# Expert outputs added up in DRAM, second-layer weights loaded in quarters, 16-bit turning of score maxima

### What is the reference?

```python
def xattn(query, context, mask):            # query = layernorm(x), 32 x 112 x 256; context 32 x 375 x 256
    q, k, v = split(query @ Wq.T + bq), split(context @ Wk.T + bk), split(context @ Wv.T + bv)
    scores = einsum('bhqd,bhkd->bhqk', q, k) / 4
    scores = where(mask == 0, -1e10, scores)
    return merge(softmax(scores) @ v) @ Wo.T + bo

def ffn(hidden_states):                     # hidden_states = layernorm(x)
    flat = hidden_states.reshape(-1, h)
    logits = flat @ router_w.T + router_b
    topk_vals, topk_idx = top_k(logits, 2)
    topk_w = softmax(topk_vals, axis=-1)
    out = zeros_like(flat)
    for e in range(8):
        cw = sum(where(topk_idx == e, topk_w, 0.0), axis=-1)
        y = gelu(flat @ w1[e].T + b1[e], approximate=False)
        y = y @ w2[e].T + b2[e]
        out = out + y * cw[:, None]
    return layernorm12(out.reshape(b, s, h) + hidden_states, ln_w, ln_b)

x = x + xattn(layernorm(x), ctx_1024, ctx_1024, mask)
x = x + ffn(layernorm(x))
```

### Which lines change?

In the first block the maxima are kept as 16-bit floats, already divided by 2^15, in a tile with zeroed columns, and turned by a product with a 16-bit identity matrix in place of a float transposition. The running count per expert is no longer added by TensorE (products with a single row `one`) but by VectorE. Each token's list entry now holds its row number and the difference of its two chosen logits. The normed rows are stored twice, in `rows` and in `total`. Some pieces change their place in the order of a step.

In the second block the loads of the second layer's weights are issued after the first two tiles' gathers have landed, a quarter (two experts) at a time, and TensorE waits for the quarter that it needs. The routing weights are worked out per list place; ScalarE multiplies each tile's output by them, and an indirect DMA adds the tile to `total`, each tile after the one before it has landed.

The third block loads only `total`. It does no sums of its own; GpSimd does all products with `ln_w`, a group at a time, and eight of the adds of `X`. The last two blocks share one set of semaphores with what is kept throughout, so none are cleared between them.

```diff
@@ -351,6 +352,7 @@
                 sp.wait_ge(loaded["x"], 16)
                 sp.wait_ge(n_made, i - 2)
                 sp.dma_start(row_tiles[i - 3], xn2[:, 1 - u, :]).then_inc(n_stored[1 - u], 16)
+                sp.dma_start(first_total[i - 3], xn2[:, 1 - u, :]).then_inc(n_stored[1 - u], 16)
...
-        nc.gpsimd.memset(one[:], 1.0).then_inc(spread_set, 1)
-        for k in range(2):
-            for n, base in enumerate((1, 1 + k * B * S)):
-                nc.gpsimd.iota(codes[:, n, :, k], pattern=[[S, B]], base=base, channel_multiplier=1).then_inc(spread_set, 1)
+        nc.gpsimd.iota(codes[:, :, 0], pattern=[[1, B]], base=1, channel_multiplier=B).then_inc(spread_set, 1)
+        nc.gpsimd.memset(prod[:, 2:4, 1, :], 0.0).then_inc(spread_set, 1)
 
         def root1(k):
...
+            pool.wait_ge(spread_set, 8)
             pool.wait_ge(placed_all, 32)
             pool.wait_ge(positioned, ready)
             if not isinstance(b, int) or b >= 2:
                 pool.wait_ge(spread[u], left)
-            nc.gpsimd.tensor_copy(slot[:, u, :], position[:]).then_inc(slotted, 1)
-            nc.gpsimd.tensor_copy(code[:, u], codes[:, :, b, :].rearrange("p n k -> p k n")).then_inc(slotted, 1)
+            nc.gpsimd.tensor_copy(slot[:, u, :], position[:, 0:2]).then_inc(slotted, 1)
+            nc.gpsimd.tensor_copy(code[:, u, :, 0], codes[:, b, :].to_broadcast([S, 2])).then_inc(slotted, 1)
+            for k in range(2):
+                nc.gpsimd.tensor_tensor(code[:, u, k, 1:2].bitcast(F32), position[:, 2 + k:3 + k], position[:, 3 - k:4 - k],
+                                        ALU.subtract).then_inc(slotted, 1)
             pool.wait_ge(placed_all, 32)
             pool.wait_ge(slotted, copied)
             for k in range(2):
...
-                nc.scalar.mul(neg_top[:, 1, :], bank["M1"][0:PAIRS // 2, 0:2 * S], -1.0 / TOP_UNIT).then_inc(top_out[1], 1)
+                nc.scalar.mul(neg_top[:, 1, :], bank["M1"][0:PAIRS // 2, 0:2 * S], -1.0).then_inc(top_out[1], 1)
+            if attend:
...
             dve.wait_ge(a_scored[h], made)
-            V.tensor_tensor_reduce(sa[h % NA][0:S, 0:T], sa[h % NA][0:S, 0:T], mask_add[:], 1.0, -3.0e38,
-                                   ALU.add, ALU.max, top[:, u, h:h + 1]).then_inc(a_top[h], 1)
+            V.tensor_tensor_reduce(sa[h % NA][0:S, 0:T], sa[h % NA][0:S, 0:T], mask_add[:], 1.0 / TOP_UNIT, -3.0e38,
+                                   ALU.add, ALU.max, top[:, u, 2 * h // H, h % 2, at:at + 1]).then_inc(a_top[h], 1)
...
@@ -772,16 +778,26 @@
                 V.tensor_scalar(newton[:, 1:2], newton[:, 0:1], first_root[:], -0.5, ALU.mult, ALU.mult).then_inc(refined, 1)
             if place:
                 dve.wait_ge(done["RK"], i - 4)
-                V.tensor_tensor(prod[:], pick[:], bank["RK"][0:S, 0:E].unsqueeze(1).to_broadcast([S, 2, E]),
+                reached(dve, counted, i - 5)
+                V.tensor_tensor(prod[:, 2:4, 0, :], pick[:], L[:, i - 5, :].unsqueeze(1).to_broadcast([S, 2, E]), ALU.mult)
+                V.tensor_tensor(prod[:, 0:2, 1, :], pick[:], run[:].unsqueeze(1).to_broadcast([S, 2, E]), ALU.mult)
+                V.tensor_tensor(prod[:, 0:2, 0, :], pick[:], bank["RK"][0:S, 0:E].unsqueeze(1).to_broadcast([S, 2, E]),
                                 ALU.mult).then_inc(prodded, 1)
...
+            if place:
+                dve.wait_ge(prodded, i - 4)
+                reached(dve, slotted, 4 * (i - 5))
+                V.tensor_reduce(position[:].unsqueeze(2), prod[:].rearrange("p k n e -> p k (n e)"), AX.X,
+                                ALU.add).then_inc(positioned, 1)
+                V.tensor_tensor(run[:], run[:], bank["RK"][0:S, E:2 * E], ALU.add).then_inc(counted, 1)
...
                 bank_free("M1", i)
                 for q in range(2):
-                    last = nc.tensor.transpose(bank["M1"][0:PAIRS // 2, q * S:(q + 1) * S],
-                                               top[:, w, 8 + q:16:2], ident[0:S, 0:S])
+                    last = MM(bank["M1"][0:TURNED, q * S:(q + 1) * S], top[:, w, 1, q, :], ident16[:],
+                              start=True, stop=True)
                 last.then_inc(done["M1"], 1)
             if project:
...
-                    out = bank["RK"][0:S, n * E:(n + 1) * E]
-                    MM(out, one[:], run[0:1, :], start=True, stop=False)
-                    last = MM(out, weights[:], both[:], start=False, stop=True)
+                    last = MM(bank["RK"][0:S, n * E:(n + 1) * E], weights[:], both[:], start=True, stop=True)
                 last.then_inc(done["RK"], 1)
+            if attend:
+                attend_scores(8)
             if find:
                 find_max(10, i, u)
-            if attend:
-                attend_scores(8)
...
+        sp.dma_start(b1[:], t["b1"]).then_inc(b1_in, 16)
+        for u in range(2):
+            sp.wait_ge(rows_in[u], 16 * SUB)
         for q in range(4):
+            if q > 0:
+                sp.wait_ge(w2_in, 32 * q)
             for n, name in enumerate(("w2h", "w2l")):
                 flat = keep[name][:].rearrange("p e f d -> p (e f d)").rearrange("p (q n) -> p q n", q=4)
                 sp.dma_start(flat[:, q, :], w2_halves[n].rearrange("p (q b) n -> q p (b n)", q=4)[q]).then_inc(w2_in, 16)
+            if q == 0:
+                sp.dma_start(b2[:].rearrange("p e d -> p (e d)"), t["b2"].to_broadcast([P, E * D])).then_inc(loaded, 16)
         sp.wait_ge(w2_in, 16 * 8)
 
...
             made = counted(i + 1)
-            pool.wait_ge(loaded, 32)
-            pool.wait_ge(y_out, made)
+            if not isinstance(i, int) or i >= 1:
+                added = counted(by_parity(i - 1, 1 - u))
+                pool.wait_ge(loaded, 16)
+                pool.wait_ge(y_stored[1 - u], added)
+            pool.wait_ge(loaded, 16)
+            pool.wait_ge(y_weighted, made)
             for s in range(SUB):
-                nc.gpsimd.indirect_dma_start(y, bass.IndirectOffsetOnAxis(ap=put_now[:, u, s:s + 1], axis=0),
-                                             ys[:, u, s, :], None).then_inc(y_stored[u], 16)
+                nc.gpsimd.indirect_dma_start(total, bass.IndirectOffsetOnAxis(ap=put_now[:, u, s:s + 1], axis=0),
+                                             ys[:, u, s, :], None, compute_op=ALU.add).then_inc(y_stored[u], 16)
 
         pool.wait_ge(found, 1)
         nc.gpsimd.indirect_dma_start(listed_raw[0:NB, :], None, places.rearrange("(n p) c -> n (p c)", p=P),
...
             if second:
                 e2 = pe.value_load(tile_expert[0:1, bass.ds(i - 1, 1)], min_val=0, max_val=E - 1)
+                if isinstance(i, int) and i <= 2:
+                    quarters = pe.to_reg((e2 >> 1) * 32 + 32)
...
-                        if isinstance(i, int) and i == 1:
-                            pe.wait_ge(w2_in, 16 * 8)
+                        if isinstance(i, int) and i <= 2:
+                            pe.wait_ge(w2_in, quarters)
...
+            if second:
+                if isinstance(i, int) and i == 1:
+                    act.wait_ge(weights_set, 1)
+                act.wait_ge(y_out, i)
+                for s in range(SUB):
+                    at = (i - 1) * SUB + s
+                    last = nc.scalar.mul(ys[:, 1 - u, s, :], ys[:, 1 - u, s, :],
+                                         weight[:, at:at + 1] if isinstance(i, int) else weight[:, bass.ds(at, 1)])
+                last.then_inc(y_weighted, 1)
 
...
-        V.tensor_copy(listed_f[0:NB], listed_raw[0:NB].rearrange("b (p c) -> b c p", c=2)).then_inc(split, 1)
+        raw = listed_raw[0:NB].rearrange("b (p c) -> b c p", c=2)
+        V.tensor_copy(listed_f[0:NB, 0, :], raw[:, 0, :])
+        V.tensor_copy(listed_f[0:NB, 1, :], raw[:, 1, :].bitcast(F32)).then_inc(split, 1)
         dve.wait_ge(sorted_in, 1)
-        tick(V.tensor_copy(take[:], hb[0][:, 0:NB]))
+        tick(V.tensor_copy(put[:], hb[0][:, 0:NB]))
+        tick(V.scalar_tensor_tensor(take[:], put[:], float(B * S), put[:], ALU.is_le, ALU.mult))
         V.tensor_copy(take_now[:].rearrange("p u s -> p (u s)"), take[:, 0:2 * SUB]).then_inc(take_set, 1)
-        V.tensor_copy(put[:], hb[1][:, 0:NB]).then_inc(listed, 1)
-
-        over = lambda a: a.to_broadcast([S, B, E])
-        for k in range(2):
-            tick(V.tensor_reduce(m[k][:], L[:], AX.X, ALU.max))
-            if k == 0:
-                tick(V.tensor_tensor(key[:], L[:], over(m[k][:]), ALU.is_equal))
-                tick(V.tensor_tensor(key[:], key[:], falling.unsqueeze(1).to_broadcast([S, B, E]), ALU.mult))
-                tick(V.tensor_reduce(first_at[:], key[:], AX.X, ALU.max))
-                tick(V.tensor_tensor(key[:], key[:], over(first_at[:]), ALU.is_equal))
-                tick(V.scalar_tensor_tensor(L[:], key[:], -3.0e38, L[:], ALU.mult, ALU.add))
-        V.tensor_tensor(m[1][:], m[1][:], m[0][:], ALU.subtract).then_inc(gap, 1)
+        V.tensor_copy(over[:], hb[1][:, 0:NB]).then_inc(listed, 1)
```

(145 more changed lines are left out.)

256 lines of the change are left out of this document (55 added, 201 removed).

### What does the profiler show before the change?

How to read it: one execution, slowest core, us unless ns; L and a number is a source line. 1 busy time by engine, 2 the same in 40 slices (tenths; PEclk the granted TensorE clock), 3 DMA queues, 4 the chain that set the end, 5 groups by cost and what they waited for, 6 DMA issues and landing times. The chain is left out here.

```text
span 1151.0 us, 34115 instructions
## 1 busy us (share of the span) xinstructions
PE 1007.9 (88%) x10726; PEld 826.2 (72%) x10727; DVE 800.5 (70%) x2624; ACT 549.9 (48%) x1241; POOL 541.3 (47%) x756
## 2 busy tenths in 40 slices
PE   2499999999999999999997139999999999999481
PEld 1267778778787787787875128888888888898350
DVE  5888888788888888888874146566565665655278
ACT  1266766677667767776663013233332323233152
POOL 4342465565655656656545323343433433332265
PEclk9799999999999999999998559999999999999686
DMA  9657677777676776766750081111111111120594
GB/s 239 171 153 184 168 180 183 167 176 171 180 178 170 177 184 178 177 171 177 171 125 19 7 360 42 52 48 43 55 41 50 50 41 55 46 46 29 134 275 126
DMA packets 133499, 149.62 MB, mean 130 GB/s; under 512 B 39408, under 2 KB 119114, under 8 KB 132296
## 3 DMA queue, kind: packets, MB, share of 16 engines
q1 hardware_dynamic: 124632, 130.48, 44.1%
q0 software_dynamic: 8816, 18.49, 5.4%
HBM read 94.10 MB, written 54.71 MB: 129 GB/s over the span
## 5 line engine op out<-in xcount | busy, mean ns | idle before, releaser
L681 DVE CUSTOM_DVE_ANT_0 sa<-sa,mask_add 112x375 f32<-112x375 f32 x512 | 281.2, 556 | 71.4 <-PE sa L919 64.7
L510 ACT ACTIVATE pt<-sb 125x448 f32<-125x448 f32 x384 | 205.7, 545 | 115.2 <-PE sb L938 113.4
L1353 ACT ACTIVATE g<-hb,b 128x256 f32<-128x256 f32 x280 | 117.3, 470 | 270.4 <-PE hb L1313 270.4
L919 PE MATMUL sa<-stack 96*112 96x375 f16 x512 | 164.7, 332 | 24.3 <-DMA stack<-spill 21.1
L1242 POOL DMA_INDIRECT y<-ys,put_now x70 | 74.4, 1063 | 225.1 <-DVE ys L1455 214.4
L1311 PE MATMUL hb<-xt,w1h 128*128 128x256 f16 x560 | 153.2, 274 | 1.7 <-DVE xt L1434 1.7
L1441 DVE CAST hh<-g 128x512 f16<-128x512 f32 x140 | 59.7, 427 | 135.3 <-ACT g L1353 135.1
L1313 PE MATMUL hb<-xt,w1l 128*128 128x256 f16 x560 | 153.3, 274 | 0.0
L1312 PE MATMUL hb<-xt,w1h 128*128 128x256 f16 x560 | 153.2, 274 | 0.0
L1328 PE MATMUL yb<-w2l,hh 128*128 x560 | 152.7, 273 | 0.0
L1327 PE MATMUL yb<-w2h,hh 128*128 x560 | 152.7, 273 | 0.0
(11 more groups left out here) (243 smaller groups left out, 2374.8 us busy)
## 6 DMA issues: line engine op xcount, KB each, us to landing
stack<-spill SPq DMA_DIRECT2D x192, 149.8 KB, 3.9
w_in<-in_w SPq DMA_DIRECT2D x32, 512.0 KB, 6.3
ct<-in_ctxT SPq DMA_DIRECT2D x32, 375.0 KB, 4.9
spill<-kh SPq DMA_DIRECT2D x64, 187.5 KB, 2.7
w_halves<-w_out SPq DMA_DIRECT2D x32, 256.0 KB, 2.7
spill<-qh SPq DMA_DIRECT2D x64, 112.0 KB, 3.0
y<-y SPq DMA_DIRECT2D x16, 448.0 KB, 11.2
spill<-kl SPq DMA_DIRECT2D x32, 187.5 KB, 3.1
```

The costliest lines, as they stand in the source:

```text
L510: nc.scalar.activation(pt[0:KC, n, :], sbk[n % NS][0:KC, 0:HG * S], ACT.Exp, scale=SCORE_SCALE).then_inc(b_exp[n], 1)
L681: V.tensor_tensor_reduce(sa[h % NA][0:S, 0:T], sa[h % NA][0:S, 0:T], mask_add[:], 1.0, -3.0e38, ALU.add, ALU.max, top[:, u, h:h + 1]).then ...
L919: MM(sa[h % NA][0:S, 0:T], stack[0:96, u, h // 2, T + q:T + q + S], stack[0:96, u, h // 2, 0:T], start=True, stop=True).then_inc(a_scored[ ...
```

### How fast was the old version?

| | |
|---|---|
| median of 3 runs | 1159.73 us (1158.34 to 1160.47) |
| profiled execution | 1153.04 us, span 1151.0 us |
| TensorE busy, whole span | 1007.9 us, 88% |
| TensorE busy, 50 to 560 us (attention loop) | 501.3 of 510 us |
| VectorE, ScalarE, GpSimd busy there | 426.6, 353.9, 289.0 us |
| last store of list entries begins | 650.3 us |
| second block's first instruction, its first row transposition | 660.3 us, 680.5 us |
| last product of the second block ends | 1070.5 us |
| third block's first load of `y` issued, last load landed | 1079.9 us, about 1115 us |
| DMA traffic while these loads run | about 275 GB/s |
| VectorE's last operation ends | 1146.0 us |
| a tile of the second block | about 10.9 us |

### Faster or slower?

Change in run time: +0.57%.

The changed kernel takes 1165.94 us (median of 12 runs, 1159.11 to 1179.73) and the kernel before 1158.82 us in the same rounds: ratio 1.0057, 95% interval 1.0033 to 1.0081 (the ratio leaves out two of the 12 runs, 1178.16 and 1179.73 us, in which the chip was in a slower state). It is slower by 0.6%; 1113 us was forecast. The profiled execution took 1162.17 us with a span of 1160.3 us (before 1151.0).

The account below looks back on a forecast made before the run. Three stages in sequence, so savings add: TensorE bounds the attention loop, GpSimd paces the last stage. 22 + 7 + 18 = 47 us, 1159.7 - 47 = 1113 us; range 1098 to 1130.

Parts of the forecast that it names:

- TensorE is 98% busy and almost never waits, so what is taken from it shortens the loop by 22 us: Attention loop: turns save 0.2 us, dropped single-row products 0.6 us; 0.8 us over some 28 full iterations, 22 us.
- extra row store, three small VectorE operations and a longer GpSimd pair lie beside the path: Attention loop: these additions lie beside TensorE's path, so no time was counted for them.
- the drain cancels: Drain of about five tiles: the added store, VectorE operations and GpSimd code roughly cancel what TensorE saves.
- 7 us at the start of the experts: Expert stage start: weights behind the gathers save 4 us from the list fetch and 3 from the first gather.
- the weights stay out of the way from there on: Expert stage: the first quarter of the weights, 2 MB, should land before the first layer is through.
- the longer hand-over is paid back by the dropped semaphore clear, net 0: Hand-over to the last stage: ScalarE's weighting and the adding scatter lengthen it by what the dropped clear gives back.
- 18 us from the last stage: Last stage: with one load GpSimd sets the pace, 37 us; end near 1133 instead of 1151, 18 us saved.
- The feared opposite: Expert tiles: adding scatters wait for each other beyond 10.9 us; at 15 us, 143 us added, 1256 us; slower 0.05.

### Why was the prediction wrong?

The main cause: in the attention loop TensorE, made 0.9 us a step faster, waits for the load of its operands `stack`, and the list-entry scatters, which the change moved ahead of that load, make it late. The part of the kernel up to the last scatter was forecast 22 us shorter and came out 10.9 us longer, which is 33 of the 56 us between forecast and measurement. With the small scatters and the sum ahead of them put back in their old place and all else changed, the kernel took 1162.86 us, ratio 0.9887 (0.9815 to 0.9959) to the kernel before; as changed it took 1232.66 us on the same chip, ratio 1.0546 (1.0448 to 1.0643), with 55.0 us of waits for the operands instead of 18.9. With the scatters taken out altogether (and with them the routed sums and part of the work behind the loop) the ratio was 0.9586 (0.9501 to 0.9670). In the first measurement of the change, ratio 1.0057, it is the same wait at a smaller size: 17.1 us against 1.8 before.

- Step "TensorE is 98% busy and almost never waits, so what is taken from it shortens the loop by 22 us": this failed. The work left, 0.91 us a step (0.8 had been forecast), but from step 2 to step 28 the loop took 462.8 us instead of 463.1. An engine's busy share says what bounds the loop now, not how near the next bound is. The chain of keys stored to DRAM, loaded back and used is that bound. Without any scatter a step took 17.2 us, with 12.3 us of waits for the load over the loop, where the kernel before has 17.74 and TensorE alone would allow 16.7 to 16.9. So, as an estimate from these figures (on different chips), only some 0.5 of the 0.9 us were to be had. With the savings alone, in the old order, the kernel took 1176.08 us against 1171.26, ratio 1.0056 (0.9993 to 1.0119): a step is 16.88 us where the load was in time and up to 22.1 where it was late. The late ones were those with a scatter ahead of the load: 0.48 to 3.40 us of wait in each of the 11 steps (of 24) with a scatter 0.18 us or more ahead, at most 0.19 us in the others. Why the same order of instructions now puts scatters ahead of the load, where the kernel before has them 1.13 us behind it, wasn't followed up.
- The order itself was not in the sum at all. The kernel before with nothing but the changed order took 1205.93 us, ratio 1.0302 (1.0255 to 1.0349). The timelines show what it moved: the first scatter was issued 1.13 us behind the operand load and is now 0.5 to 1.35 us ahead of it. A load issued 2.0 us behind a scatter got 78 packets of its queue through in its first 2.8 us, at 0.41 us each, and one issued 0.9 us ahead of its scatter 364 at 0.076. The Trainium skill, "DMA: Bandwidth & Descriptors", section "Queues, rings and completion order", says that each DMA engine takes turns between the queues it has work for, packet by packet; the trace agrees in that packets of both queues stand in one window (29 and 78). That the turns make a packet five times as long no run here shows, and two stretches speak against it: in one, the traffic was at 255 GB/s while all 32 packets of a scatter passed, and at 79 in the 2.3 us behind; in another, 2.6 us long, no scatter packet stood at all, and the load came at 33 GB/s behind those of the scatter before it.
- Step "extra row store, three small VectorE operations and a longer GpSimd pair lie beside the path": right for the store. With it alone the kernel took 1173.07 us, ratio 1.0018 (0.9961 to 1.0074). The GpSimd part and the sum ahead of it don't lie beside the path, as the scatters hang on them; what their greater length alone costs wasn't tried. Step "the drain cancels": from the copy of `att` in step 28 to the last scatter it grew by 5.8 us, with 3.08 us waited for a load at 600.03 and a granted clock of 0.53 in the 4 us behind it, where it had been 1.00.
- Start-up, in no term: the copy of `att` in step 0 comes 6.5 us later (92.64 instead of 86.09). It comes at 89.5 with the changed order alone, between 87.9 and 89.9 with the second store or TensorE's savings alone, and between 88.0 and 96.0 in the other variants of the change. What sets it stays open.
- Step "7 us at the start of the experts": right in size. The list fetch lands in 2.6 us instead of 6.6, and block start to first turned row is 7.3 us shorter. But the claim that the weights stay out of the way from there on failed: the bias was queued behind the first quarter, and the third tile's gather waits for it. SyncE's issues, GpSimd and PE in the timeline of the changed kernel:

```profile
687.05 0.33 SPq L1226 DMA_DIRECT2D w2h<-w_halves  x1
...
687.91 0.42 SPq L1228 DMA_DIRECT2D b<-in_b  x1
...
697.45 1.18 POOL L1246 DMA_INDIRECT xr<-rows,take_now  x1 [12.30 <-DMA b<-in_b]
...
702.94 1.12 PE L1294 MATMUL tb<-ident3f,xr 128*128 128x128 f32 x4 [7.29 <-DMA xr<-rows,take_now]
```

  The stage grew by 12.1 us. With the bias loaded at once it was 6.3 us shorter on one chip (396.6 against 402.9). Of the rest, some 4 us are the tiles, 11.13 us each instead of 11.02; the last 2 us stay open.
- Step "the longer hand-over is paid back by the dropped semaphore clear, net 0": failed, it is 5.7 us longer. From the start of VectorE's last `ys` to the issue of the last tile's first scatter is 5.0 us instead of 1.5, as ScalarE weights in between and the scatter waits for the adding scatter before it:

```profile
1087.69 0.91 ACT L1383 ACTIVATE ys<-ys,weight 128x256 f32<-128x256 f32 x2 [2.78 <-DVE ys L1479]
...
1091.90 1.55 POOL L1259 DMA_INDIRECT total<-ys,put_now  x1 [2.80 <-DMA total<-ys,put_now]
...
1101.77 0.13 POOL L1558 MEMSET minus_half<- 112x32 f32 x1 [6.46 <-POOLq L1662]
```

  Behind it GpSimd idles 6.46 us without the clear and had idled 5.05 us with it, so the clear had cost nothing that can be seen.
- Step "18 us from the last stage": 12.6 came. One load and a chain on GpSimd it is, but the chain was mis-sized: the products start 13.2 us after the first load's issue instead of 11, and from there the chain is 39.1 us long, where the same sum had given 35.8. The sum had GpSimd busy all the time with 0.75 us a row. In fact its work there takes 30 us (a product over six rows 3.42 us, 0.57 a row), and for 9 us it idles until ScalarE has normed the next group, as below before 1128.99. Beside this, the loads of the kernel before had been read wrongly: the last of them lands at 1124.2, not near 1115; the sum doesn't use it. Large GpSimd operations also hold up small ones of VectorE:

```profile
1128.99 3.42 POOL L1549 TENSOR_TENSOR z<-z,ln_w 112x1536 f32<-112x1536 f32 x1 [2.30 <-ACT z L1537]
1129.24 3.19 DVE L1582 TENSOR_SCALAR ve<-mv 112x6 f32<-112x6 f32 x1
```

  A VectorE operation on 6 elements a partition lasts 3.19 us and ends with GpSimd's. The Trainium skill, "SBUF — State Buffer", section "Who interferes with whom", calls the ports that the two share a lock held for the whole instruction, and the trace agrees. How much of the stage's length that is isn't shown: with GpSimd's work cut up by batch row the stage was 57.5 us instead of 58.7, but GpSimd was then busy for 39.8 us instead of 32.2.
- The feared opposite, adding scatters slower than the tile's 10.9 us, didn't happen: one takes 1744 ns on GpSimd instead of 1063, lands in 3.9 us instead of 2.5, and a tile takes 11.13 us.

Together, after minus before: attention −22 forecast and +10.9 measured, up to the experts' first turned row −7 and −6.8 (with the half microsecond between the blocks), the expert loop 0 and +12.1, hand-over 0 and +5.7, last stage −18 and −12.6.

Even with the scatters back in their old place the change gains only 1.1% where 4% had been forecast, as its waits for the load are still 18.9 us.

Left open: which of the two moved pieces matters, the early sum of VectorE or the place in GpSimd's order (they were put back together); why a load's packet takes 0.41 us behind scatter packets; the 6.5 us at start-up; and why the same change loses 0.6% in one measurement and 5% on another chip. The distance of scatter and load differs between the two (−0.50 and −1.31 us), but what sets that distance wasn't tried.

### What carries over to other kernels?

Before taking work from an engine that is 98% busy, time the next chain around the loop, here store, load back and first use, and count only the slack between the two: a turn of that chain took 17.2 us even without scatters, and the step 17.74. A change of order is a term of the sum like any other: list for each DMA which transfers are now issued ahead of it, the tiny ones too. Small scatters belong behind a load that the critical engine waits for, placed by the order of the instructions; a wait on the in-order engine that issues them held up everything behind it.

### What was not expected of the hardware?

- The 32 tiny packets of a scatter slow a load on another queue in the 2 to 3 us behind them: 33 GB/s instead of 142 in its first 2.8 us, and a landing of 4.9 us instead of 3.1, while they themselves take 0.8% of the engines' time. While they pass the rate need not be lower: 255 GB/s in one such stretch, 79 behind it.
- A wait of 1.89 us of TensorE was followed by 4 us at a granted clock of 0.58, with PE busy for 3.97 of them.
- A scatter that adds costs GpSimd 1744 ns on average instead of 1063.
